# The last slot of a phase ahead of the next phase's rows

**Profile.** One profiled execution on the slowest core, in us unless ns is written; L12 is line 12 of the kernel. 1 busy time (PEld: TensorE's weight loads), 2 busy tenths in 40 slices (PEclk: granted clock), 3 DMA queues, 4 the chain that ended last, 5 costly groups with the idle time before them and its releaser, 6 DMA issues.

```text
span 1003.0 us, 19990 instructions
## 1 busy us (share of the span) xinstructions
PE 824.2 (82%) x6331; PEld 755.6 (75%) x6331; DVE 680.0 (68%) x2803; ACT 441.1 (44%) x1091; POOL 436.5 (44%) x469
## 2 busy tenths in 40 slices
PE   4999998978894998888986999898878899788900
PEld 1859987867784998788986888787868789777900
DVE  6847888957962588487876788678776797343322
ACT  3424452432321555355554646554653555453500
POOL 4100111250240046266673757376753757274065
PEclk9999998989985999889999999999998999999955
DMA  9995011101013525364443555444734643477222
GB/s 270 412 394 146 1 43 42 57 30 43 34 73 111 166 79 154 103 171 114 143 147 91 156 151 179 127 117 142 214 113 136 191 147 104 135 214 211 70 60 76
DMA packets 117689, 134.56 MB, mean 134 GB/s; under 512 B 14560, under 2 KB 89424, under 8 KB 117584
## 3 DMA queue, kind: packets, MB, share of 16 engines
q1 hardware_dynamic: 104056, 107.01, 34.5%
q0 software_dynamic: 12288, 25.19, 8.5%
q10 hardware_dynamic: 1240, 1.08, 0.4%
HBM read 136.49 MB, written 58.74 MB: 195 GB/s over the span
## 4 chain that ended last, share of the span: by engine, by line
PE 44%; DVE 16%; DMA 12%; POOL 10%; ACT 8%; issue 7%; SPq 3%; DVEq 0%; POOLq 0%; ACTq 0%
PE bank L1762 9%; PE bank L1636 8%; DMA xs<-xs_d 5%; POOL w L808 5%; POOL xs_d L816 5%; PE bank L1746 3%; DMA w<-ys_d,idx 3%; ACT hid L644 3%; PE bank L1748 3%; PE bank L1747 3%; PE bank L1727 2%; PE bank L1625 2%; PE bank L1626 2%; PE bank L1627 2%; PE bank L1642 2%
## 5 line engine op out<-in xcount | busy, mean ns | idle before, releaser
L808 POOL DMA_INDIRECT w<-ys_d,idx x192 | 184.2, 959 | 183.6 <-DMA ys_d<-ysb 127.8
L1762 PE MATMUL bank<-wb,hid 128*128 128x128 f32 x1824 | 237.8, 287 | 0.0
L816 POOL DMA_INDIRECT xs_d<-xh,idx x192 | 189.4, 987 | 111.2 <-issue 52.2
L1762 PEld LDWEIGHTS bank<-wb,hid 128*128 128x128 f32 x1824 | 228.5, 204 | 0.2 <-issue 0.2
L644 ACT ACTIVATE hid<-bank,wb 128x256 f32<-128x256 f32 x456 | 180.1, 486 | 10.8 <-PE bank L1748 10.7
L1746 PE MATMUL bank<-xT_hi,wb 128*128 128x256 f32 x456 | 141.5, 310 | 27.9 <-ACT hid L644 18.0
L651 ACT CAST xT_hi<-bank 128x256 fp32r<-128x256 f32 x114 | 42.1, 370 | 260.6 <-PE bank L1727 174.8
L626 ACT ACTIVATE hid<-bank,bias 128x512 f32<-128x512 f32 x128 | 85.7, 688 | 119.6 <-PE bank L1627 119.0
L1262 DVE TENSOR_TENSOR xT_lo<-bank,xT_hi 128x256 fp32r<-128x256 f32 x114 | 47.9, 421 | 125.3 <-ACT xT_hi L651 99.1
L1748 PE MATMUL bank<-xT_lo,wb 128*128 128x256 f32 x456 | 131.2, 288 | 0.0
L1747 PE MATMUL bank<-xT_hi,wb 128*128 128x256 f32 x456 | 130.9, 287 | 0.0
(11 more groups left out here) (274 smaller groups left out, 1357.3 us busy)
## 6 DMA issues: line engine op xcount, KB each, us to landing
wb<-pk_d SPq DMA_DIRECT2D x114, 514.0 KB
wb<-pk_d SPq DMA_DIRECT2D x114, 320.0 KB
xs<-xs_d SPq DMA_DIRECT2D x114, 128.0 KB
ys_d<-ysb SPq DMA_DIRECT2D x114, 128.0 KB
xs_d<-xs SPq DMA_DIRECT2D x2, 4608.0 KB, 27.5
ys_d<-xs SPq DMA_DIRECT2D x2, 4608.0 KB, 35.1
pk_d<-wb SPq DMA_DIRECT2D x12, 512.0 KB, 3.2
raw<-in_L_ffn_w SPq DMA_DIRECT2D x4, 1024.0 KB, 8.0
```

The costliest lines, as they stand in the source:

```text
L808: G.indirect_dma_start(out=gy[:, t % RING, k], out_offset=None, in_=ys_d[r % 2][:, :], in_offset=bass.IndirectOffsetOnAxis(ap=idx[r % 2][: ...
L816: G.indirect_dma_start(out=xs_d[r % 2][:, :], out_offset=bass.IndirectOffsetOnAxis(ap=idx[r % 2][:, k, t:t + 1], axis=0), in_=xh[:, t], in ...
L1762: ins = T.matmul(y[:, t * D:(t + 1) * D], hid[s % 2][:, f, t * P:(t + 1) * P], wb2[s % 2][:, f * D:(f + 1) * D], start=(f == 0), stop=(f = ...
```

**Timings so far.**

| | before |
|---|---|
| median of 3 runs | 1006.21 us (1001.86 to 1006.94) |
| profiled execution | 1004.69 us, span 1003.0 us |
| TensorE busy | 824.2 us (82%) |
| VectorE busy | 680.0 us (68%) |
| ScalarE busy | 441.1 us (44%) |
| GpSimd busy | 436.5 us (44%) |
| chain that ended last | PE 44%, DVE 16%, DMA 12%, POOL 10%, ACT 8%, issue 7% |

**Computes.**

```python
def _moe_layer(x, rw, rb, g, b, w1, b1, w2, b2):
    logits = jnp.einsum('bsh,he->bse', x, rw) + rb
    probs = jax.nn.softmax(logits, axis=-1)
    vals, idx = jax.lax.top_k(probs, K)                    # K = 2 of E = 4
    vals = vals / vals.sum(axis=-1, keepdims=True)
    ...                                                    # xhat: layernorm of x
    xe = xhat[None] * g[:, None, None, :] + b[:, None, None, :]
    h = jax.nn.gelu(jnp.einsum('ebsh,ehf->ebsf', xe, w1) + b1[:, None, None, :], approximate=False)
    y = jnp.einsum('ebsf,efh->ebsh', h, w2) + b2[:, None, None, :]
    expert_out = x[None] + y
    comb = jnp.einsum('bsk,bske->bse', vals, jax.nn.one_hot(idx, E, dtype=x.dtype))
    return jnp.einsum('bse,ebsh->bsh', comb, expert_out)
...
xn = _layernorm(x, axis=-1)
x = x + _L0_attn_ref(xn, ...) + _L0_ffn_ref(xn, ...)       # four layers in _L0_ffn_ref
```

**Patch.** SyncE, in the last slot of a phase (k = NS - 1), stores that slot's results and only then loads the next phase's first rows, which were loaded one slot earlier in the program. ScalarE and VectorE put the copies of the next phase's first two slots at the end of the last slot, and VectorE does the last slot's bias add before them. TensorE runs the last slot's second layer and the attention of that slot before the transposes of the next phase's first two slots, and then the first layer of its first slot.

```diff
--- before.py
+++ after.py
@@ -557,20 +557,22 @@
                 if g + 3 <= LAST:
                     fetch(g + 3)
                 if g > 0:
-                    store_y(g - 1)
+                    if k > 0:
+                        store_y(g - 1)
                     if g + 1 <= LAST:
                         load_wb2(g + 1)
+                if k == NS - 1:
+                    store_y(g)
                 if g + 3 <= LAST:
+                    if k == NS - 1:
+
+                        load_xs(g + 1)
+                        load_xs(g + 2)
                     if k < NS - 3 or k == NS - 1:
                         load_xs(g + 3)
                     load_wb1(g + 3)
-                    if k == NS - 2:
-
-                        load_xs(g + 2)
-                        load_xs(g + 3)
                 if p == NP - 1 and k in (3, 5, 7, 9):
                     store_out(NP, k - 3)
-            store_y(LAST)
             for j in range(0, NPAIR, 2):
                 store_out(NP + 1, j)
             sp.wait_ge(st_out, 16 * NPAIR)
@@ -717,13 +719,15 @@
                     for q, (a, z) in enumerate(PAIRS):
                         if k == z + 5:
                             r_weigh(p + 1, q)
-                if g + 2 <= LAST and k != NS - 2:
+                if g + 2 <= LAST and k < NS - 2:
                     keep_tx(g + 2)
-                if g < LAST:
+                if k < NS - 1:
                     gelu(g + 1)
                 attend(g)
-                if g + 2 <= LAST and k == NS - 2:
+                if k == NS - 1 and g < LAST:
+                    keep_tx(g + 1)
                     keep_tx(g + 2)
+                    gelu(g + 1)
 
         @block.gpsimd
         def _(pool):
@@ -1549,23 +1553,25 @@
             keep_lo(1, 1)
             for g in range(LAST + 1):
                 p, k = divmod(g, NS)
-                if g > 0:
+                if k > 0:
                     keep_y(g - 1)
-                if g < LAST and k == NS - 1:
-                    keep_lo(g + 1, 0)
+                if k == NS - 1:
+                    keep_y(g)
                 attend(g)
-                if g + 2 <= LAST and k != NS - 2:
+                if g + 2 <= LAST and k < NS - 2:
                     keep_lo(g + 2, 0)
                 routing(p, k, True)
                 routing(p, k, False)
                 exact(p, k)
+                if k == NS - 1 and g < LAST:
+                    keep_lo(g + 1, 0)
+                    keep_lo(g + 2, 0)
                 if p == NP - 2 and 15 <= k < 19:
                     add_x((k - 15) * GT, GT)
                 if p == NP - 1 and 10 <= k < 14:
                     if k == 10:
                         dve.wait_ge(dve_out, B)
                     add_x(HT + (k - 10) * GT, GT)
-            keep_y(LAST)
             own.wait()
             for j in range(NPAIR):
                 r_combine(NP + 1, j)
@@ -1894,14 +1900,11 @@
                 if k < NS - 2 and g + 2 <= LAST:
                     transposes(g + 2)
                 slot_outputs(g)
-                if k < NS - 2:
-                    attend(g)
-
-                if k >= NS - 2:
-                    attend(g)
-                    if g + 2 <= LAST:
-                        transposes(g + 2)
+                attend(g)
+
                 if k == NS - 1 and g < LAST:
+                    transposes(g + 1)
+                    transposes(g + 2)
                     slot_hidden(g + 1)
 
 
```

**Effect.** The kernel now needs 1.2% less time.

The changed kernel took 994.42 us (median of 4 runs, 992.95 to 995.62) against 1006.58 us before (median of 4, 1001.86 to 1010.65). The ratio is 0.9884, 95% interval 0.9847 to 0.9921: 12.2 us less, 1.2%. The profiled execution took 995.6 us, with a span of 993.9 us.

A forecast was written before the change was run, and what follows sets the result against it. At the five borders it took a loop through the two half-batches (scatter before row loads, last store before gathers) as the bound; 15 us from borders plus 15 us from gathers, 30 us, gave 976 us, range 952 to 994.

The forecast's parts named there:

- 15 us from the five borders: At the five borders between phases: first layer starts 3 us sooner at each, with outputs and attention moved into TensorE's idle time.
- 15 us from earlier gathers: GpSimd's gathers start some 10 us sooner, so half of VectorE's remaining 33 us of waits comes back on the path.
- delays the gathers by some 10 us: At a border, rows are transposed at 640.19, the last slot's store leaves at 647.52, gathers begin at 650.24.
- 33 had been estimated: VectorE's 65.2 us wait for gathered rows before the combine: half estimated to belong to the kernel's end, 33 us remaining.
- it gave 3 us: First border: outputs end near 415, rows land near 417.5, first layer starts near 419 instead of 422.06.
- its way to a slower kernel: Later loads leave TensorE idle, first layer at lower clock: 2 us lost per border, nothing from gathers, 1016 us; slower 0.06.
- the 7.7 us that the prediction read as work in the way: First border, before: first layer starts 7.7 us after the rows came, the last slot's outputs running for 3.78 us between.
- VectorE's exact-norm work ahead of the low parts of the new rows: At the borders, part of the feared slower case: VectorE does this work first; 2 us lost per border in all.

**Why the prediction was wrong.**

The forecast was 976 us: 15 us from the five borders, the places where one phase follows another, and 15 us from earlier gathers. The direction was right and the size was not; the measured gain is 12.2 us, and 994.42 us lies 0.4 us above the range given.

**The main cause of the gain is the early store.** The reasoning was that the last slot's store, held behind the next slot's gelu, delays the gathers by some 10 us, and that about half of VectorE's waits for gathered rows inside the phases would come back. The gathers now begin 8.6 to 11.1 us earlier, measured against the first slot's bias add; the waits inside the phases went from 31.1 us to none (33 had been estimated); and the phases became 9.8 us shorter between the borders. With SyncE's order alone put back, the store late and the loads early, the kernel took 999.20 us, against 987.94 with the store early and the loads just ahead of it. So the mechanism was right and its term too large: about 10 us where 15 were taken, half of the waits having been a guess at the share that comes back. It was about a third.

**The step that failed is "five borders give 15 us".** In the profiled execution they gave nothing: from the last scatter to the first slot's bias add the five took 105.6 us before and 108.2 after. In a second profiled execution of the changed kernel, on another chip, they took 98.7 us. Against the one profiled execution of the kernel before, at best some 7 us came of the 15. The step took one border, the first, and multiplied. There the estimate held: it gave 3 us, and the first layer did come 2.8 us sooner after the last scatter (9.97 us against 12.78). But that border had the longest stretch between transposes and first layer, 7.71 us; at the others it was 3.41 to 6.26. And the delay of the loads, behind the last slot's bias add and its store, was taken from the same border. Over all five, moving the outputs away won 14.9 us and the later loads took 13.4 back. At the fifth border the last slot's bias add began 7.9 us after the last scatter was issued; the load that used to leave 4.36 us after the scatter left 8.99 us after it, and 5.34 us after it with the loads put ahead of the store.

**The low clock changed its place and was not in the sum.** The prediction named it as its way to a slower kernel. It was there before: after waits of 3.20 to 7.80 us the granted clock was 0.56 to 0.61 at four of the five borders, between the transposes and the first layer, where TensorE then ran the last slot's outputs; the first layer behind them, up to the slot's second, took 3.7 us at 0.99 to 1.00. So a part of the 7.7 us that the prediction read as work in the way was the clock's. With the outputs gone from there, TensorE waits idle for the rows and then runs the next slot's first layer at the low clock: 0.51 at the third border, the lower of its two levels (1.2 GHz), where it had waited 5.80 us. Up to its second layer the slot then took 4.71 to 5.76 us at the five borders. As an estimate, TensorE's time at these places times the share of the clock that was missing, the clock cost about 9 us before, and about 12 and 5 us in the two profiled executions of the changed kernel. That this cost was on the path is shown by the run whose waits were filled with transposes of the identity: the same layer ran at 1.00 (2.4 GHz), its stretches were 8.0 us shorter in sum, the kernel took 986.74 us, and the ratio to before went from 0.9884 to 0.9762. The Trainium skill, "TensorE: Matmul & The Clock Gate", section "What's actually happening", says that the throttled state is the default and that activity releases it; the trace agrees.

Taken together, and each by its own run: the new order of TensorE, VectorE and ScalarE with SyncE unchanged, 9.6 us; the early store on top of it, with the loads kept ahead, 11.3 us more. The change puts the loads behind the store, and of these 20.9 us it keeps 12.2. The rest is there when the loads go first (ratio to before 0.9775), and just as much when they stay behind the store and TensorE's wait is filled (0.9762), or with both (0.9760; 978.35 us against 990.21 for the changed kernel on the same chip). How much of it is the load's place and how much the clock stays open.

VectorE's exact-norm work ahead of the low parts of the new rows, which the prediction also feared, cost nothing at the third border: it began at 633.69 and 634.74 in groups of 1.13 us, and was done before the rows were transposed at 636.44. An earlier piece of the same work stood in the way there instead: VectorE was at it from 626.89 on, and only at 630.63 began the bias add of the slot before the last, although TensorE had turned to the last slot's outputs at 628.68. The stores, and so the loads, come behind that bias add; what this cost was not measured.

**What to carry to other kernels.**

A store that frees another engine's long job should leave as early as it can, but not at the price of the load that the busiest engine waits for: where one queue issues both, put the load first if its data are ready by then. When the work that stood behind a wait is moved ahead of it, what comes next inherits the clock that the wait costs: look where the low clock stood before, and where it will stand after. Read every border before multiplying one, and more than one execution before adding them up.

**What the runs showed that was not expected.**

The clock fell behind short pauses too, and did not always. The changed kernel was profiled in two executions, on two chips. At the first border TensorE's longest pause was 1.18 us in both, but in one of them the granted clock went down during the first layer (a stretch of that execution, PEclk again the third number from the end):

```profile
418.10:421.90 3.80, 3.80 (x21) 3.75 (x20) 1.69 (x4) 1.68 (x4) 2.89 (x4) 0.55 0.22 56
```

In the other it stayed up:

```profile
417.00:420.00 3.00, 2.69 (x23) 2.52 (x22) 1.84 (x4) 1.57 (x4) 2.39 (x3) 1.00 0.26 71
```

The stretch from first layer to the next second layer took 4.74 us in the one and 3.67 in the other. Why it fell in one and not the other was not tried. In the kernel before it stayed at 1.00 at the fifth border, behind a wait of 2.29 us.

Rows also took longer to come at some borders than at others, and the store just ahead of their loads is not the reason. In the two profiled executions of the changed kernel that store left 0.63 to 0.95 us ahead of the loads at all ten borders, but the rows were transposed 2.3 to 2.5 us after the loads left at seven of them, and 3.4 to 3.6 us after at three. What goes with the difference is a load of second-layer weights (320 KB) on the same queue:

```profile
631.78 0.35 SPq L515 DMA_DIRECT2D wb<-pk_d  x1
```

It left 1.07 to 1.42 us ahead of the rows' loads at those three borders, as here at the third (632.85), and 2.2 to 3.4 us ahead at the other seven. No run moved it alone, so that it is the cause is not shown.
